# Row numbers of the scatter converted on ScalarE in place of VectorE

## What was changed

ScalarE converts the four positions of a quad to integers with an activation right behind their sums. VectorE's `index` and its three places in the order of work are gone. ScalarE's wait for the conversion now names the quad before, and the conversion's wait for the scatters of eight quads ago is ScalarE's.

```diff
-INDEX_FIRST = 2
...
-            def index(q):
-                dve.wait_ge(s_pos, q + 1)
-                if q >= INDEX_RING:
-                    c0 = (q - INDEX_RING) * QUAD
-                    for load in sorted({c // LOAD_TILES for c in range(c0, c0 + QUAD)}):
-                        dve.wait_ge(s_scatter[load % EDGE_SLOTS], 16 * LOAD_TILES * (load // EDGE_SLOTS + 1))
-                v.tensor_copy(pos_i[:, q % INDEX_RING, :], pos_f[:, q % 4, :]).then_inc(s_index, 1)
-
...
-                if q < INDEX_FIRST:
-                    index(q)
-                if q == NQ - 1:
-                    index(q - 1)
-                    index(q)
...
-                if INDEX_FIRST <= q - 1 < NQ - 2:
-                    index(q - 1)
...
             def positions(q):
                 act.wait_ge(s_rank, q + 1)
-                if q >= 4:
-                    act.wait_ge(s_index, q - 3)
-                act.wait_ge(s_pos, q)
+                if q >= 1:
+                    act.wait_ge(s_index, q)
...
+            def index(q):
+                act.wait_ge(s_pos, q + 1)
+                if q >= INDEX_RING:
+                    c0 = (q - INDEX_RING) * QUAD
+                    for load in sorted({c // LOAD_TILES for c in range(c0, c0 + QUAD)}):
+                        act.wait_ge(s_scatter[load % EDGE_SLOTS], 16 * LOAD_TILES * (load // EDGE_SLOTS + 1))
+                a.activation(pos_i[:, q % INDEX_RING, :], pos_f[:, q % 4, :], ACT.Copy).then_inc(s_index, 1)
...
             for q in range(NQ):
                 positions(q)
+                index(q)
```

## The program it belongs to

```python
in_deg  = minimum(segment_sum(ones, dst), 511)
out_deg = minimum(segment_sum(ones, src), 511)
edge_proj = edge_attr @ W_sum + b_sum
sum3d = segment_sum(edge_proj, src)
h = maximum(layernorm(x), 0)
out = x + h + z_in[in_deg] + z_out[out_deg] + sigmoid(cent @ W_cent + b_cent) \
        + sigmoid(vor @ W_vor + b_vor) + sum3d
```

## Where the time went without the edit

| | |
|---|---|
| median of 3 runs | 2481.67 us (2478.19 to 2484.17) |
| profiled execution | 2482.59 us, span 2480.7 us |
| TensorE busy | 1577.1 us, 64% |
| VectorE (DVE) busy | 1687.3 us, 68% |
| ScalarE (ACT) busy | 815.4 us, 33% |
| GpSimd (POOL) busy | 1851.6 us, 75% |
| ScalarE idle until an edge load landed (L887) | 1145.4 us |

### One profiled run, no edit

The page is one execution under the profiler, slowest core; times in us unless marked ns, Lnnn a source line. Parts: engine busy times, 40 slices in busy tenths (PEclk is TensorE's granted clock), DMA queues, the critical chain, the costliest instruction groups (busy, mean ns, idle before and its releaser), DMA issues.

```text
span 2480.7 us, 40112 instructions
## 1 busy us (share of the span) xinstructions
PE 1577.1 (64%) x8689; PEld 1170.5 (47%) x8689; DVE 1687.3 (68%) x5737; ACT 815.4 (33%) x4073; POOL 1851.6 (75%) x1869
## 2 busy tenths in 40 slices
PE   5756666766767432228766766555677776687776
PEld 1234544544545210016555555444566664566665
DVE  7867678888878621549888755444676665797767
ACT  3423322334333432534433332322233233001323
POOL 5777777777777777777777777777777777766776
PEclk7858766667775555558898887767799888898889
DMA  4356544445555553348777676666688777798997
GB/s 135 103 153 192 151 134 132 134 137 161 155 155 152 156 175 106 101 125 233 210 209 213 205 213 187 190 184 182 207 252 244 234 226 216 189 245 204 245 248 194
DMA packets 485070, 451.89 MB, mean 182 GB/s; under 512 B 72407, under 2 KB 444637, under 8 KB 484828
## 3 DMA queue, kind: packets, MB, share of 16 engines
q1 hardware_dynamic: 402782, 300.08, 45.0%
q0 software_dynamic: 78752, 136.44, 17.6%
q10 hardware_dynamic: 3294, 12.80, 1.6%
HBM read 319.28 MB, written 129.59 MB: 181 GB/s over the span
## 4 chain that ended last, share of the span: by engine, by line
POOL 23%; DMA 13%; issue 10%; DVE 5%; PE 3%; DVEq 1%; SPq 1%; ACT 0%; POOLq 0%; ACTq 0%
POOL sorted L529 22%; DMA edge_ring<-in_L_gnn_z_out_dram,out_i 4%; DMA piece_ring<-sorted 4%; DMA sorted<-edge_ring,pos_i 3%; DMA edge_ring<-in_edge_attr_dram 2%; PE bank L1019 2%; DVE acc L713 2%; DVE hot_n L686 1%; POOL edge_ring L546 1%; DVE gate_normed L752 0%; DVE base L801 0%; DVEq L713 0%; SPq L424 0%; PE bank L1038 0%; DVEq L401 0%
## 5 line engine op out<-in xcount | busy, mean ns | idle before, releaser
L529 POOL DMA_INDIRECT sorted<-edge_ring,pos_i x1660 | 1604.6, 967 | 527.5 <-issue 480.2
L1019 PE MATMUL bank<-piece_ring,hot_n 128*125 128x129 f32 x4920 | 866.1, 328 | 204.5 <-DVE hot_n L686 179.3
L1019 PEld LDWEIGHTS bank<-piece_ring,hot_n 128*125 128x125 f32 x4920 | 773.2, 227 | 346.5 <-DVE hot_n L686 305.0
L686 DVE SCALAR_TENSOR_TENSOR hot_n<-bank,wkey,piece_ring 128x250 f32<-128x250 f32 x1230 | 580.3, 472 | 478.0 <-DMA piece_ring<-sorted 453.9
L880 ACT ACTIVATE junk<-bank,mark_col 128x100 bf16<-128x100 f32 x1664 | 547.9, 340 | 180.9 <-PE bank L996 179.3
L1002 PE MATMUL bank<-hot_w,after_b 128*128 128x400 bf16 x416 | 177.7, 427 | 574.2 <-ACT junk L880 573.7
L887 ACT ACTIVATE edge_ring<-key_f 128x5 f32<-128x5 f32 x332 | 70.4, 212 | 1146.0 <-DMA edge_ring<-in_edge_attr_dram 1145.4
L713 DVE TENSOR_TENSOR acc<-bank,acc 125x129 f32 x1230 | 349.4, 284 | 41.5 <-issue 26.9
L1002 PEld LDWEIGHTS bank<-hot_w,after_b 128*128 128x128 bf16 x416 | 46.1, 111 | 643.9 <-ACT junk L880 643.8
L880 ACT ACTIVATION_READ_ACCUMULATOR junk<-bank,mark_col 128x1 f32 x1664 | 335.9, 202 | 0.0
L1045 PE MATMUL bank<-hot_dl,hot_dh 128*125 128x100 bf16 x1661 | 201.6, 277 | 30.0 <-DVE hot_dh L621 27.5
(11 more groups left out here) (109 smaller groups left out, 1145.3 us busy)
## 6 DMA issues: line engine op xcount, KB each, us to landing
piece_ring<-sorted SPq DMA_DIRECT2D x1230, 130.0 KB
edge_ring<-in_edge_attr_dram SPq DMA_DIRECT2D x332, 320.0 KB
sorted<-edge_ring,pos_i POOLq DMA_INDIRECT x1660
base<-in_x_dram SPq DMA_DIRECT2D x20, 560.0 KB
out_dram<-base ACTq DMA_DIRECT2D x19, 560.0 KB
out_dram<-base SPq DMA_DIRECT2D x9, 560.0 KB
base<-out_dram SPq DMA_DIRECT2D x9, 560.0 KB
edge_ring<-in_L_gnn_z_out_dram,out_i POOLq DMA_INDIRECT x100, 6.9
```

Source lines behind the costliest of these rows:

```text
L529: g.indirect_dma_start(rows, bass.IndirectOffsetOnAxis(index, 0), edge_ring[:, slot, at, :], None).then_inc(s_scatter[slot], 16)
L686: v.scalar_tensor_tensor(out=hot_n[:, n % HOT_SLOTS, 0:G, :], in0=iota_ps.unsqueeze(1).to_broadcast([P, G, LOC]), scalar=wkey[:, s % 2, c: ...
L1019: last = t_.matmul(to, hot_n[:, n % HOT_SLOTS, k, :], piece_ring[:, n % PIECE_SLOTS, k, 0:SUM], start=(k == 0), stop=(k == ROW_GROUPS[s] - 1))
```

## On the chip

About level: a run takes 0.18% less time than it did.

The changed kernel took 2475.24 us (median of 11 runs, 2473.03 to 2481.89) beside 2481.45 us of the kernel before (11 runs, 2477.43 to 2484.17). The ratio is 0.9982, with a 95% interval of 0.9974 to 0.9990: faster, by some 4.5 us of 2481.

A forecast was written before the change was run, and what follows sets the result against it. The prediction took GpSimd's scatters to bound the kernel until 2135 us, with row loads, folds and gathers behind. Removing two early waits gave 2481.7 - 2.7 = 2479 us, range 2471 to 2486 us.

The forecast's parts named there:

- the two early waits of GpSimd: GpSimd's waits of 0.85 and 2.45 us behind VectorE's key work; their removal gives 2.7 us beyond the usual gap.
- The sum: Whole kernel: 2481.7 - 2.7 = 2479 us.
- the class within 0.2%: Whole kernel: a time within 0.2% of before, chance 0.66; faster by over 0.2% had 0.24, slower 0.10.
- the stage behind the last scatter: Behind 2135 us: runs on row loads, folds and gathers and keeps its work.
- the 77.8 us that the prediction took off VectorE: Casts removed from VectorE, which is idle for a third of the span.
- GpSimd's scatters bound the kernel until 2135 us: From 22.1 to 2134.3 us: 1604.6 us of scatters and 480.2 us of 0.3 us gaps between them.
- Such waits: GpSimd's waits for row numbers behind the first scatter: 51 of 53 are about as long as the usual 0.3 us gap.
- ScalarE's new work is hidden: ScalarE gains 0.2 us a quad, about 88 us, hidden by 1145 us idle for edge loads and by TensorE's products.
- waited for old scatters: ScalarE's new wait for old scatters lies behind the edge ring's: six slots of five tiles, tighter than eight quads.
- The way to the slower side: VectorE's earlier folds make piece loads crowd scatters; 4 ns more on each of 1660 costs 7 us: 2488 us.

## Looking back

### Why the prediction was right

**Where the gain would come from.** The prediction gave the change 2.7 us: the two early waits of GpSimd, 0.85 and 2.45 us, less the usual gaps of 0.3 us. The end of these two waits is the main cause of the measured gain. After the change both are gone, and the last scatter starts 3.2 us earlier (2132.4 us against 2135.6). With only the first 8 quads converted on ScalarE the ratio to the kernel before was 0.9990; with none converted there, and VectorE casting nine early quads one place sooner, it was 0.9988, both beside 0.9982 for the change. With the two waits left in and all later quads on ScalarE it was 0.9995, with an interval that holds 1. Seven kernels of this study are without the two waits; their ratios run from 0.9976 to 1.0005, and the mean is 0.9987, some 3 us. So most of the gain needs no other engine: it needs row numbers that do not stand behind VectorE's lists and keys (quad 4 was converted at 46.7 us and is at 33.5 us).

**The size.** The sum gave 2479 us, the runs 2475.24: 6.2 us less than before by the medians, some 4.5 by the ratio (0.18%, in the class within 0.2% that had been given 0.66). The term that was undersized is the rest beside the two waits. The prediction had nothing for it, as the stage behind the last scatter keeps its work; in the profiled executions it is 0.5 us by the last scatter and 2.3 us behind it. Two possible causes in the change were tried: with VectorE's waits for the positions put back alone the ratio was 0.9976, with its casts (of a constant) put back alone 0.9981, both at the level of the change. So VectorE's relief is not shown to be worth anything. It is also smaller than the 77.8 us that the prediction took off VectorE: that is the sum of the casts' records, and VectorE's busy time fell by 31.8 us, while its wait for piece loads grew by 30.7. And the stage behind the last scatter took between 340.6 us (ScalarE converting 8 quads only, so with hardly any relief) and 346.4 us (VectorE casting a constant) over the profiled executions of this study, 345.1 before and 342.8 after; 2.3 us are within that spread. TensorE's clock doesn't order it: the mean granted clock in that stage was 0.91 of full speed in the shortest, 0.90 in the longest, 0.89 before and 0.91 after. Against all this stands one kernel, the changed one in which VectorE still waits for the positions and casts a constant in each old place: it had 1.0005 with the early waits gone; with its two extra tiles elsewhere it had 0.9990. What is left beside the early waits, one or two us, is open: too small for eleven or twelve runs whose own spread is some 8 us.

**That GpSimd's scatters bound the kernel until 2135 us.** They did: 1660 of them with 0.3 us between two leave no room for a gain in the steady part, and in the changed kernel GpSimd still waited 28.0 us for row numbers, 18.9 of it before the first scatter and the rest in 30 waits that are as long as the gap they stand in. Such waits were rightly counted as nothing. One kernel showed the other side of it: with VectorE converting quads 0 to 5 at the top of their own quad, and so waiting for ScalarE's sums, GpSimd stood idle for 6.81 us and the ratio was 1.0020.

**That ScalarE's new work is hidden.** The conversion takes 205 ns, estimated at 212, and comes while TensorE works on the release (conversion of quad 3 at 30.80 us, next sums at 32.05). ScalarE's wait for edge loads fell from 1145.4 to 1092.4 us: 53 of its 80 us of new busy time came out of that, and the rest out of other idle time. In the profile after, no conversion waited for old scatters.

**The way to the slower side.** It asked for scatters that are 4 ns longer, because a VectorE that runs ahead lets piece loads crowd them. Their mean went from 967 to 966 ns, so it did not come about here. Its 2488 us were also too high by its own terms: they add 7 us to the time before without the 2.7 us that the early waits give back, which makes 2486. Longer scatters do occur, but not by that mechanism: with 8 quads on ScalarE, so with hardly any relief of VectorE, they were 3.6 us busier than in the changed kernel, and the last of them started no earlier than in the kernel before.

### What to carry to other kernels

Where one engine is fed by a small conversion on a busy in-order engine, look for the few waits that are longer than the feeding engine's usual gap; here 2 of 54 carried most of the gain, and the total of 37.8 us told nothing of it. Put the conversion directly behind the work that makes its input, on the engine that makes it; that fixes its place as well. Moving it up on the busy engine worked too when the input was there by then (ratio 0.9988), but one place further up it made that engine wait and cost more than it saved (1.0020). Work taken from an engine that isn't the bottleneck, 31.8 us of busy time here, was not shown to be worth anything. When you price such work, take the engine's busy time and not the sum of the records: here the records added up to 77.8 us.

### What the runs showed of the hardware

A scatter takes GpSimd 0.96 us, but some take up to 1.8. They coincide with operations of VectorE. The timeline of the changed kernel with waits and casts of a constant put back on VectorE:

```profile
1170.45 0.96 POOL L532 DMA_INDIRECT sorted<-edge_ring,pos_i  x1 [0.30 <-issue]
...
1171.62 0.47 DVE L756 SCALAR_TENSOR_TENSOR gate_normed<-rows_b,vec_cols 125x256 f32<-125x256 f32 x1
1171.71 1.54 POOL L532 DMA_INDIRECT sorted<-edge_ring,pos_i  x1 [0.30 <-issue]
...
1172.01 0.42 DVE L768 TENSOR_TENSOR base<-base,gate_normed 125x256 f32<-125x256 f32 x1
...
1172.34 0.48 DVE L756 SCALAR_TENSOR_TENSOR gate_normed<-rows_b,vec_cols 125x256 f32<-125x256 f32 x1
...
1173.56 0.96 POOL L532 DMA_INDIRECT sorted<-edge_ring,pos_i  x1 [0.30 <-issue]
```

The scatter that starts beside the first of three operations with two inputs in SBUF takes 1.54 us in place of 0.96. In the kernel before, 68 of the 1660 scatters are over 60 ns longer than their median of 958 ns, 14.5 us in sum, and 59 of these 68 start while such an operation runs. This fits what the Trainium skill states in "SBUF — State Buffer", section "SBUF: two separate sides": a VectorE operation with two SBUF inputs and a GpSimd operation that reads SBUF exclude each other for a whole instruction. The trace agrees in part, by coincidence: 53 more scatters start during such an operation and are not longer, and no run here took such an operation away.

The sum of the scatters shifts by a few microseconds with small edits elsewhere, as much as this change is worth. On one chip it was 1604.4 us with the 408 later quads on ScalarE, 1606.8 with waits and casts of a constant on VectorE, and 1607.6 with the first 8 quads on ScalarE. That this depends on how the two engines happen to stand to each other is a reading, and not shown: of the 3.6 us between the last of these and the changed kernel 2.1 lie in the long scatters (16.2 us against 14.1), and the rest in a median of 959 ns in place of 958. Four of the eleven kernels profiled had a median of 962 ns. The chip alone doesn't settle it, as two of them shared a chip with a kernel that had 958; what does stays open.
